# Layer norms of a vision tower kernel: wide products without a use between TensorE's own

**Trace summary.** The page is one execution under the profiler, slowest core; times in us unless marked ns, Lnnn a source line. Parts: engine busy times, 40 slices in busy tenths (PEclk is TensorE's granted clock), DMA queues, the critical chain, the costliest instruction groups (busy, mean ns, idle before and its releaser), DMA issues. The chain is left out here.

```text
span 2512.1 us, 31265 instructions
## 1 busy us (share of the span) xinstructions
PE 2072.5 (83%) x9966; PEld 1483.5 (59%) x9966; DVE 1450.2 (58%) x2416; ACT 1034.4 (41%) x2286; POOL 1173.6 (47%) x942
## 2 busy tenths in 40 slices
PE   7797519947899999999987669889996999926996
PEld 5576317736555655655544548745674667726995
DVE  6466404443899999999997554631244246541222
ACT  3213103316788888888873343321221023311221
POOL 1200364542789899898896241050143045333221
PEclk9696659966899999999999567789895989957997
DMA  7003123342111111111110000320122000061112
GB/s 281 12 1 85 39 83 93 109 127 64 34 50 37 52 51 42 45 51 52 44 42 18 27 12 1 77 63 1 50 66 64 1 1 1 1 182 58 37 38 84
DMA packets 74219, 136.64 MB, mean 54 GB/s; under 512 B 13697, under 2 KB 61008, under 8 KB 69133
## 3 DMA queue, kind: packets, MB, share of 16 engines
q1 hardware_dynamic: 59982, 109.12, 14.6%
q0 software_dynamic: 14080, 25.53, 3.0%
HBM read 91.36 MB, written 46.28 MB: 55 GB/s over the span
## 5 line engine op out<-in xcount | busy, mean ns | idle before, releaser
L1983 POOL TENSOR_TENSOR mamba_seen<-mamba_state,mamba_c_all 128x774 f32<-128x774 f32 x256 | 440.6, 1740 | 85.1 <-DVE mamba_state L2280 81.5
L2280 DVE TENSOR_TENSOR_SCAN mamba_state<-mamba_decay,mamba_inject_ps 128x774 f32<-128x774 f32 x256 | 450.0, 1758 | 1.9 <-ACT mamba_decay L2189 1.9
L2063 PE MATMUL mamba_y_ps<-mamba_seen,bimamba_ident 128*128 128x387 f32 x1024 | 376.0, 489 | 1.7 <-POOL mamba_seen L1983 1.5
L2189 ACT ACTIVATE mamba_decay<-mamba_dt,mamba_A 128x256 f32<-128x256 f32 x768 | 329.6, 499 | 10.6 <-DVE mamba_state L2280 9.0
L2266 DVE TENSOR_TENSOR mamba_inject_ps<-mamba_dtu,mamba_b_ps 128x774 f32<-128x774 f32 x256 | 248.0, 969 | 22.6 <-PE mamba_b_ps L2049 13.4
L2063 PEld LDWEIGHTS mamba_y_ps<-mamba_seen,bimamba_ident 128*128 128x128 f32 x1024 | 176.4, 192 | 86.5 <-POOL mamba_seen L1983 4.0
L3114 POOL TENSOR_TENSOR collab_keys<-collab_k_all,collab_mixing 108x1548 f32<-108x1548 f32 (+1 forms) x32 | 89.8, 2826 | 140.0 <-POOLq L67 81.5
L1523 POOL DMA_INDIRECT geluexp_z<-geluexp_mlp_sent_rows,geluexp_mlp_rows x40 | 52.6, 1316 | 151.2 <-DVE geluexp_mlp_sent_rows L1620 143.1
L2049 PE MATMUL mamba_b_ps<-mamba_parts,bimamba_sel 128*128 128x258 bf16 x256 | 72.0, 281 | 61.8 <-DVE mamba_inject_ps L2266 58.3
L1548 PE MATMUL geluexp_mlp_hid_ps<-geluexp_mlp_xt,geluexp_mlp_held 96*128 96x128 f32 x960 | 115.5, 277 | 0.0
L1294 POOL DMA_INDIRECT grouped_z<-grouped_mlp_sent_rows,grouped_mlp_rows x80 | 77.8, 972 | 79.1 <-DVE grouped_mlp_sent_rows L1420 59.6
(11 more groups left out here) (744 smaller groups left out, 4708.8 us busy)
## 6 DMA issues: line engine op xcount, KB each, us to landing
mamba_c_all<-mamba_c SPq DMA_DIRECT2D x32, 1032.0 KB, 5.5
grouped_xs<-embed_empty SPq DMA_DIRECT2D x1, 7760.0 KB, 27.5
grouped_mlp_rows<-grouped_xs SPq DMA_DIRECT2D x20, 388.0 KB
grouped_x_tok<-grouped_z SPq DMA_DIRECT2D x16, 384.0 KB, 6.0
geluexp_up<-in_geluexp_up SPq DMA_DIRECT2D x1, 4608.0 KB, 26.2
geluexp_down<-in_geluexp_down SPq DMA_DIRECT2D x1, 4608.0 KB, 37.2
shared_xs<-embed_empty SPq DMA_DIRECT2D x1, 3880.0 KB, 34.7
geluexp_xs<-embed_empty SPq DMA_DIRECT2D x1, 3880.0 KB, 41.2
```

The costliest lines, as they stand in the source:

```text
L1983: pool.tensor_tensor(seen[:, s % SEEN_BUFS].rearrange("p (c n) -> p c n", c=IC), state[:, s % STATE_BUFS].rearrange("p (c n) -> p c n", c=IC),
L2063: mm = pe.matmul(y_ps[:, i, 0:PART], ident[:], seen[:, s % SEEN_BUFS, i * PART:(i + 1) * PART], start=False, stop=(n == STATES - 1))
L2189: ins = act.activation(decay[:, buf, c, :, a:b], by_item(dt[:, t % 2])[:, c, :, a:b], ACT.Exp, scale=A[:, back(t), c, n:n + 1])
L2280: dve.tensor_tensor_scan(flat[0], flat[1], flat[2], 0.0, ALU.mult, ALU.add).then_inc(sem["scanned"], 1)
```

**Starting point.**

- Median of 3 runs: 2514.97 us (2514.25 to 2518.3)
- Profiled execution: 2514.3 us, its span 2512.1 us
- Mean granted TensorE clock: 0.862
- PE busy: 2072.5 us (83%)
- DVE busy: 1450.2 us (58%)
- POOL busy: 1173.6 us (47%)
- ACT busy: 1034.4 us (41%)

**Computes.**

```python
def _layernorm(x, axis=-1, eps=1e-05):
    m = jnp.mean(x, axis=axis, keepdims=True)
    v = jnp.var(x, axis=axis, keepdims=True)
    return (x - m) / jnp.sqrt(v + eps)
...
    h = _L0_tok_ref(x, ...)
    h = jnp.concatenate([jnp.broadcast_to(cls_tok, (h.shape[0], 1, h.shape[2])), h], axis=1)
    h = h + _L0_attn_ref(_layernorm(h, axis=-1), ...)
    h = h + _L0_ffn_ref(_layernorm(h, axis=-1), ...)
    h = h + _L1_attn_ref(_layernorm(h, axis=-1), ...)
    h = h + _L1_ffn_ref(_layernorm(h, axis=-1), ...)
    h = h + _L2_attn_ref(_layernorm(h, axis=-1), ...)
    h = h + _L2_ffn_ref(_layernorm(h, axis=-1), ...)
    h = h + _L3_attn_ref(_layernorm(h, axis=-1), ...)
    h = h + _L3_ffn_ref(_layernorm(h, axis=-1), ...)
    return h
```

**Modification.** TensorE makes products of a zeroed bf16 tile (128x128 stationary, 512 columns moving) into a PSUM bank that nobody reads: eight at the top of each layer norm, ahead of the wait for the constants, three and six around the second mean, one behind the means' place, one behind the variance and one behind the spread of each tile, three before the last spread and eight after it. VectorE zeroes the tile first. In the group attention the spare bank is the second bank of `out_bank`; both weight folds now go to the first one, so the second fold comes a tile later and waits until the first one is copied out.

```diff
--- before.py
+++ after.py
@@ -81,7 +81,7 @@
 
 
 def layer_norm(nc, dram, h, xn, name, prefetch=None, epsilon=1e-5, pool_beside=None, pe_beside=None, act_beside=None,
-               dve_beside=None):
+               dve_beside=None, spare_ps=None):
 
 
 
@@ -105,6 +105,10 @@
         mean_ps = st.ps("mean", [HALF, 2, 512])
         var_ps = st.ps("var", [RT, 2, 512])
         wide_ps = st.ps("wide", [HALF, 2, 512])
+        if spare_ps is None:
+            spare_ps = st.ps("spare_ps", [128, 512])[:]
+        spare = st.sb("spare", [128, 512], BF16)
+        spare_ready = st.sem("spare_ready")
         loaded = st.sem("loaded")
         consts = st.sem("consts")
         added_ready = st.sem("added_ready")
@@ -177,19 +181,32 @@
                                        rstd[:, t, c:c + 1].broadcast_to([RT, HALF]), ident[:], start=True, stop=True)
                     mm.then_inc(wide_ready, 1)
 
+                def keep_running(count):
+                    for _ in range(count):
+                        pe.matmul(spare_ps, spare[:, 0:128], spare[:], start=True, stop=True)
+
+                pe.wait_ge(spare_ready, 1)
+                keep_running(8)
                 pe.wait_ge(consts, 2)
                 mean(0)
+                keep_running(3)
                 mean(1)
+                keep_running(6)
                 pe.wait_ge(loaded, 16)
                 for t in range(TILES):
                     if t + 2 < TILES:
                         mean(t + 2)
+                    keep_running(1)
                     variance(t)
+                    keep_running(1)
                     if t:
                         spread(t - 1)
+                        keep_running(1)
                     if pe_beside:
                         pe_beside(pe, t)
+                keep_running(3)
                 spread(TILES - 1)
+                keep_running(8)
 
             @block.scalar
             def _(act):
@@ -229,6 +246,7 @@
                                       wide_ps[:, t % 2, 0:TILE].unsqueeze(1).broadcast_to([HALF, 2, TILE]),
                                       ALU.mult).then_inc(xn_ready, 1)
 
+                dve.memset(spare[:], 0.0).then_inc(spare_ready, 1)
                 centre(0)
                 centre(1)
                 for t in range(TILES):
@@ -2637,7 +2655,7 @@
         c_attn_t = st.sb("c_attn_t", [P, ITEMS])
         out_bank = st.ps("out_bank", [P, 2, 512])
         score_fold = out_bank[0:A1, 0, 0:2 * W1].rearrange("p (j f) -> p j f", j=2)
-        vg_fold = out_bank[0:A1, 1, 0:2 * VG].rearrange("p (j f) -> p j f", j=2)
+        vg_fold = out_bank[0:A1, 0, 0:2 * VG].rearrange("p (j f) -> p j f", j=2)
         loaded = st.sem("loaded")
         norm_set = st.sem("norm_set")
         folded = st.sem("folded")
@@ -2671,7 +2689,8 @@
                         mm = pe.matmul(score_fold[0:rows[i], i, :], w_turned[:, j, span(i)], w_turned[:, j, W1:2 * W1],
                                        start=(j == 0), stop=(j == 1))
                 mm.then_inc(folded, 1)
-            if t == 3:
+            if t == 4:
+                pe.wait_ge(weights_ready, 2)
                 for i in range(2):
                     for j in range(2):
                         pe.matmul(vg_fold[0:rows[i], i, 0:D],
@@ -2688,14 +2707,14 @@
                 for i in range(2):
                     act.activation(w_score[0:rows[i], i, :], score_fold[0:rows[i], i, :],
                                    ACT.Copy).then_inc(weights_ready, 1)
-            if t == 4:
+            if t == 5:
                 act.wait_ge(folded, 2)
                 for i in range(2):
                     act.activation(w_vg[0:rows[i], i, :], vg_fold[0:rows[i], i, :],
                                    ACT.Copy).then_inc(weights_ready, 1)
 
         layer_norm(nc, dram, h, xn, "groupattn_norm", loads, pool_beside=pool_beside_norm, pe_beside=fold_beside_norm,
-                   act_beside=copy_beside_norm)
+                   act_beside=copy_beside_norm, spare_ps=out_bank[:, 1, :])
 
         y_bank = st.ps("y_bank", [P, 512])
         vg_bank = st.ps("vg_bank", [P, 512])
```

**Outcome.** The edit saved 1.0% of the run time.

| | before | after |
|---|---|---|
| Median | 2515.35 us | 2490.11 us |
| Lowest to highest, 4 runs each | 2514.25 to 2518.3 | 2486.77 to 2492.07 |
| Span of the profiled execution | 2512.1 us | 2490.2 us |
| Mean granted TensorE clock | 0.862 | 0.891 |

The ratio is 0.9896, with a 95% interval of 0.9879 to 0.9914: 25 us or 1.0% faster, against the forecast 12.5 us.

What follows compares the result with a forecast made beforehand. The prediction took TensorE's ordered queue at the low clock to bound the norms. Its terms were summed to about -17 us, less some 5 us for a late clock, so -12 us: 2502.5 us, between 2489 and 2516 us.

Steps and rivals of the forecast that it cites:

- The bound: In the layer norms TensorE's ordered queue sets the pace: busy 22.37 of 23.70 us in the first, at granted 0.50.
- The gain of a tile: In each norm, a tile with three spares takes 2.8 us: 0.75 us less on four tiles, 0.3 on two.
- The sum: Within a norm 3.6 us gained against head and end costs, about zero, -0.3 us; over the kernel about -17 us.
- the folds: Weight folds inside the group attention's norm: 3.5 us gained.
- The price of the head and the end: Per norm: eight head spares delay the first mean 2.5 us, three before the last spread cost 0.6, eight last 0.8.
- The gain behind the norms: Stages behind five norms start at the high clock: 2.5, 1.5, 2, 5 and 1.5 us; none behind Mamba's output norm.
- The charge for a late clock: In the norms, a clock that rises a few microseconds late takes some 5 us of the gain back.
- The way to slower: All-zero or too sparse products do not raise the clock; six norms pay 45 spares each: about 2595 us; slower 0.13.

**Why the forecast had the direction right and half the size.**

The forecast was 2502.5 us, 12.5 us faster; measured was 2490.11 us, 25 us faster. The main cause is TensorE's granted clock. Before the change it stood at 0.50 (1.2 GHz) in five of the six norms and at 0.64 on the mean in the norm of Mamba's output. With the change it stands at 1.00 (2.4 GHz) from some microseconds after a norm's start (in the norm of Mamba's output throughout), and in the first products behind the norms, and that made the kernel faster (from 2515.35 us, ratio 0.9896, interval 0.9879 to 0.9914). With the same spare products at the same places but one column wide, the clock stayed at 0.50 in the first norm and the kernel took 2527.2 us, 0.5% more than before. With the moved weight fold alone it took 2517.5 us, ratio 1.0005, no change. The Trainium skill, TensorE: Matmul & The Clock Gate, in Part 1, says "the default state is throttled, and activity releases the throttle"; the trace agrees, with the rise to 1.00 at 82.4 us, 3.4 us after the first norm began.

**The bound: right.** The forecast said that TensorE's ordered queue sets the pace of a norm. At the low clock it does, and at the high clock too with the spares in it. With each spare between a tile's products made twice, the period of a tile went from 2.47 to 3.12 us and the first norm was 3.6 us longer for 17 products; the kernel took 2513.3 us, and the whole gain was gone. Without spares between the products, in the one norm where the high clock then lasted, tiles came every 1.88 us; TensorE's own products of a tile take 1.81 us and VectorE's instructions 1.9 us (twice 0.87 and 0.17), so there the queue was no longer the only limit.

**The gain of a tile: the step that failed.** The forecast scaled a tile by one duration, the mean's 1.37 us at the low clock and 0.79 us at the high one, and put a tile's own products at 2.15 us, with three spares at 2.8 us. Measured was 2.47 us: 0.58 us for the mean, 0.56 us for the variance, 0.67 us for the spread, by their starts, and three times 0.22 us. The own products take 1.81 us, half of 3.61. A mean's 0.79 us includes the tail of its last product, which the next one overlaps, and so does the 1.37; starts, not durations, show the ratio of two. A tile with a mean gains 1.14 us (not 0.75, and the forecast's own 3.61 and 2.8 us make 0.8), one without 0.56 us (2.45 to 1.89; not 0.3), so a norm gains 1.6 us more on four tiles and 0.5 us on two. Over six norms this step is worth some 12 us, the size of the whole error (12.5 us forecast, 25 us measured).

**The sum: wrong by a sign.** A gain of 3.6 us per norm against costs of 2.5, 0.6 and 0.8 us is a loss of 0.3 us; the forecast counted it as a gain. With 12.5 us behind the norms and 3.5 us on the folds its terms make 14.2 us, not 17, and less the 5 us for a late clock 9 us, not 12. That slip brought the forecast nearer to the result by chance. With the tile as measured, the terms give a gain of 1.8 us in the first norm; measured was 2.1 us.

**The price of the head and the end: right.** Eight spares at the low clock were to push the first mean back by 2.5 us; counted from the norm's start it came 2.4 us later (1.2 to 3.6 us). The eight at the end outlast the last scaling by 0.8 us (100.92 to 101.74), as forecast. They are not waste, though: without them the next stage began 1.0 us earlier, but the clock fell during its first products (4.13 us instead of 2.77) and the kernel took 2491.5 us, ratio 0.9909, the same within the intervals.

**The gain behind the norms: nearly right.** Forecast were 2.5, 1.5, 2, 5 and 1.5 us behind the five norms other than that of Mamba's output, in sum 12.5; measured 2.6, 1.3, 1.7, 6.0 and 2.1 us, in sum 13.7. The folds inside the group attention's norm fell from 7.4 to 4.1 us of busy time, 3.3 us against 3.5 forecast. With the spares in that norm alone the kernel was 8 us faster (2506.4 us, ratio 0.9968), and that norm and the stretch behind it gained 11.1 us in the trace.

**The charge for a late clock: too dear.** Some 5 us were put aside for it. Only in the quantised MLP's norm did the clock rise clearly late, 6.3 us after the start against 3.1 to 4.6 us in four others, and this norm gained 0.7 us instead of about 2. The charge should have been about 1.3 us in this execution. With the eight last spares of each norm left out, the same norm had the clock after 4.3 us and Mamba's norm after 6.1 us instead of 4.1; each shift of 2 us moved the last scaling by 1.0 us. In the norm of Mamba's output the clock was high from the first product on; it gained 2.5 us up to its last scaling where the forecast had next to nothing, and 0.9 us of that went to the eight spares at its end.

**The way to slower: did not come.** Products of zeros do raise the clock, and three in a tile hold it. Where the clock is low on entry, spares between the products are needed: with the 17 spares around the first means alone, the clock fell at 90.6 us, during the first spread, the first norm took 25.5 us as before, and the kernel 2508.1 us, ratio 0.9983 with an interval that reaches 1.0. Whether fewer than three in a tile would do was not tried.

**Left open.** The two profiled executions differ by 21.9 us, while the six norms and what stands behind them account for 27.3 us. 3.5 us of the difference are a clock that fell 6.4 us earlier at the end of the collaborative attention; with the fold moved alone, without any spare, the same 3.5 us were lost there. What sets the moment of such a fall, or of the rise in a norm, these traces do not show.

**What to carry to other kernels.**

If a stage's products are narrow and TensorE is busy without a pause, look at the granted clock: here busy time alone did not hold it, wide products did, and fillers that nobody reads paid for themselves. Where the clock was high on entry, in the norm of Mamba's output, the spares between the products cost more than they gave in one trace (20.4 us with them, 19.6 us without), so such a stage is worth a trial with fewer. Price the change from the starts of instructions at both clocks, not from their durations, charge every filler at full length where TensorE's queue is the bound, and count the stage behind. About half of the gain here was there.

**What the runs showed of the hardware.**

- TensorE was busy 22.37 of 23.70 us in the first norm and the clock stayed at 0.50; with the spares around the first means alone it fell from 1.00 to 0.50 at 90.6 us, with TensorE busy 6.56 of the 6.70 us up to 90.5 us. The Trainium skill, TensorE: Matmul & The Clock Gate, "Why this matters for your kernels", advises to leave TensorE no idle gaps between bursts so that the clock is kept. Here that was not enough, and the measurement decides.
- Spare products of 512 columns follow each other every 0.216 us at the high clock (eight in 1.89 us, the last one's 0.38 us taken off, over seven). The same page of the Trainium skill, "Wait — 56ns, not 53.3ns?", gives 215.7 ns; the trace agrees.
- All operands of the spare products are zero, and the clock rose all the same.
- The clock rose 3.1, 3.4, 4.1, 4.6 and 6.3 us after a norm's start, with the same eight spares at its head. With that head the rise in Mamba's norm came after 4.1 us in the change, 5.0 us with the head's spares alone, 5.2 us with the single spares doubled and 6.1 us without the last eight.
- The fall varies too: at the end of the collaborative attention it came 6.9 us behind the same VectorE instruction before the change and 0.5 us behind it after, and that cost 3.5 us.
